# The low-weight passes of 64 channels, run on 64 rows each in two halves of the array

## The chip, the cores and the metric

One Trainium2 chip, one of its cores. The metric is the device time of one execution in microseconds (us); less is better. The kernel runs on TensorE (PE; PEld is its weight load), VectorE (DVE), ScalarE (ACT), GpSimd (POOL), with SyncE (SP) issuing nearly all DMAs.

## What is computed

A convolution stage of 18 layers, then one attention and feed-forward stage per sample. Only the first stage is touched. Each of its layers is, for 16 samples of 1024 tokens of 48 channels:

```
h = x.reshape(B, L // 4, 4 * U)                  # 256 rows of 192 channels per sample
f = einsum('blu,uv->blv', h, W1)                 # 192 -> 384
f = f - mean(f, axis=1) + ln_b
f = f * rsqrt(mean(f * f, axis=1) + 1e-3)
g = gelu(f)
s = einsum('blv,vu->blu', g, W2) + b2            # 384 -> 192
out = sigmoid(rs) * h + s * CAND_W               # then a permutation of the tokens
```

There are 2 blocks of 4 + 4 + 1 layers.

## The kernel before, in words

A layer is cut into 8 steps of two samples (512 columns), so the stage has 144 steps. The 192 input channels stand in two tiles: `xa` with 128, `xb` with the last 64 (`PB`). To keep precision with fast matmuls, data and weights are split into a high part and a low rest: `xa_h`, `xa_l`, `w1a_h`, `w1a_l`, `w1b_h`, `w1b_l`. The tile `xb_hl` holds the high part of `xb` in rows 0 to 63 and the low part in rows 64 to 127; the weight tiles `w1b_h` and `w1b_l` hold the same 64 rows of weights twice, one copy in each half. So one full matmul of `w1b_l` with `xb_hl` gives low weight times high data plus low weight times low data.

**First product of a step** (`first_product`, L546 to L566): three output tiles `t` of 128 channels, each one bank of `hidden`, each from five full matmuls on 128 rows: `w1a_h·xa_h`, `w1a_l·xa_h`, `w1b_h·xb_hl`, `w1b_l·xb_hl`, `w1a_h·xa_l` (L559, L564). `f_done` is told after each tile. Ahead of tile `t` it waits until DVE has read that bank for the step two before (`gl`).

**Second product** (`second_product`, L568 to L590): 15 more full matmuls, in the order L576 and L577 per tile (each tile waits for ACT's `g_h`), three L583, three L586 (each waits for DVE's `g_l`), three L589. PE's order is first product of step n, then second product of step n-1.

**Around it**, per step: DVE adds the results of two steps before (L405, L411, L413), takes the statistics of the three tiles (L418), forms `power` (L424); POOL raises it to -0.5 (`scale`, L487); DVE forms `shift` (L433); ACT then runs six gelus (L305) and three casts to `g_h` (L315), and DVE the three rests `g_l` (L439). ACT casts `xa_h` and `xb_hl`'s upper rows two steps ahead (L278, L282; semaphore `xh`), and POOL forms `xb_hl`'s lower rows and `xa_l` (L493, L498). The DVE order of a step is: L405, L411, L413 for step n-2; `g_l` 0 of n-1; statistics 0; `g_l` 1; statistics 1 and 2; `power`; `g_l` 2; `shift`.

**SP's queue**: loads, then after every odd step a wait for the results (`evac_a`, `evac_b`), two DMAs to the scratch tensor `swap`, a wait for these, and five DMAs back into `xa` and `xb` (L249). Four pairs of steps are in turn, so a pair that is written back is read again more than three steps later.

Of the kernel before, what the change touches and what calls it, by code (L numbers as in the profile page):

```python
# [16 lines left out]
F32 = mybir.dt.float32  # L17
F32R = mybir.dt.float32r
# [6 lines left out]
P = 128  # L25
# [4 lines left out]
PB = U4 - P  # L30
KT = U8 // P
GROUPS = BATCH // 2
PAIRS = GROUPS // 2
COLS = 2 * ROWS
# [25 lines left out]
def segments():  # L60
    out, layer = [], 0
    for block in range(BLOCKS):
        u = block * UNITS
        for unit, layers, layout, way_out in (
            (u, LEVELS, LOW_FIRST, ROR),
            (u + 1, 1, LOW_FIRST, ROL),
            (u + 1, LEVELS - 1, IN_ORDER, ROL),
            (u + 2, 1, IN_ORDER, LAST if block == BLOCKS - 1 else STAY),
        ):
            out.append(Segment(layer, layers, unit, layout, way_out))  # L70
            layer += layers
    return out, layer * GROUPS


SEGMENTS, STEPS = segments()
# [29 lines left out]
def fixed_step(n):  # L105
    segs = {k: next((s for s in SEGMENTS if s.first <= n + k < s.first + s.count), None) for k in AROUND}
    return Step(n, n % 2, n // 2, segs)


def steps():  # L110

    for n in range(STEPS):
        yield fixed_step(n)
# [17 lines left out]
def tools(nc, ctx):  # L131
    sb = lambda name, shape, dt=F32: ctx.enter_context(nc.sbuf_tensor(name, shape, dt))
    ps = lambda name, shape, dt=F32: ctx.enter_context(nc.psum_tensor(name, shape, dt))
    sem = lambda name: ctx.enter_context(nc.semaphore(name))
    return sb, ps, sem
# [9 lines left out]
def convolution(nc, ctx, early, psum, x, w1, ln_bias, w2, b2, res_scale, perm, xa, xb, raw1a, prefetch):  # L145


    sb, ps, sem = tools(nc, ctx)

    early_sb, _, _ = tools(nc, early)  # L150
# [8 lines left out]

    xa_h, xa_l = sb("xa_h", [P, 2, COLS], F32R), sb("xa_l", [P, 2, COLS], F32R)  # L160
    xb_hl = sb("xb_hl", [P, 2, COLS], F32R)
    keep_a, keep_b = sb("keep_a", [P, 2, COLS]), sb("keep_b", [PB, 2, COLS])
    part_b = sb("part_b", [PB, COLS])
    stats = sb("stats", [P, 2, KT, 2, 3])
    shifted = sb("shifted", [P, 2, KT * 2])
# [7 lines left out]
    w1a_h, w1a_l, w1b_h, w1b_l, w2a_h, w2a_l, w2b = [], [], [], [], [], [], []  # L173
# [7 lines left out]
    def of(tiles, u):  # L181

        return tiles[u // UNITS][:, u % UNITS]
# [12 lines left out]
    _, ps, _ = tools(nc, psum)  # L196
    hidden = ps("hidden", [P, 2, KT, COLS])
# [5 lines left out]
             "evac_a evac_b partb out_done").split()  # L203
    S = {n: sem("s_" + n) for n in names}
    x_in = [sem(f"s_x_in{g}") for g in range(GROUPS)]
    raw_in = [sem(f"s_raw_in{i}") for i in range(2)]

    def sync(sp):
        def load_x(b):

            src = x[b].rearrange("(R r) (C c) h -> r R C (c h)", r=2, c=2)
            for r in range(2):
                sp.dma_start(tok[:, b, :, r, :], src[r]).then_inc(x_in[b // 2], 16)

        sp.dma_start(perm_sb[:, :], perm).then_inc(S["perm_in"], 16)
        for b in range(BATCH):
            load_x(b)

        for pair in range(PAIRS):
            sp.wait_ge(S["init_a"], 4 * (pair + 1))  # L220
            sp.wait_ge(S["init_b"], 4 * (pair + 1))
            sp.sem_inc(S["landed"], LANDED)


        sp.wait_ge(S["w_hi"], 4 * NU)
        sp.wait_ge(S["w_lo"], 4 * NU)
        prefetch(sp)


        for st in steps():  # L230
            if st.slot() == 0:
                continue

            sp.wait_ge(S["evac_a"], st.n + 1)
            sp.wait_ge(S["evac_b"], st.n + 1)

            sp.wait_ge(S["landed"], LANDED * (st.pairs() + PAIRS))
            if st.seg().way_out in (STAY, LAST):

                sp.sem_inc(S["swap_out"], SWAPPED)  # L240
                sp.sem_inc(S["landed"], LANDED)
                continue
            here = bass.ds(st.pair(), 1)
            sp.dma_start(swap[0:P, :], new_a[:, :]).then_inc(S["swap_out"], 16)
            sp.dma_start(swap[P:U4, :], new_b[:, :]).then_inc(S["swap_out"], 16)

            sp.wait_ge(S["swap_out"], SWAPPED * (st.pairs() + 1))
            for k, lo, hi, tile, at in PIECES:
                sp.dma_start(  # L249
                    (xa, xb)[tile][at:at + hi - lo, here, :].rearrange("c a (q m) -> c (a q) m", q=QUARTERS),  # L250
                    swap[:, k * 2 * RUN:(k + 1) * 2 * RUN].rearrange("(q c) m -> c q m", q=QUARTERS)[lo:hi],
                ).then_inc(S["landed"], 16)
# [272 lines left out]
    def tensor(pe, meanwhile):  # L525

        pe.wait_ge(S["perm_in"], 16)
        for grp in range(GROUPS):
            pe.wait_ge(x_in[grp], 64)
            if grp >= 2:  # L530

                pe.wait_ge(S["init_a"], 2 * (grp - 1))
                pe.wait_ge(S["init_b"], 2 * (grp - 1))
            for bank, lo, hi in ((0, 0, P), (1, P, U4)):
                for c in range(2):
                    for b in range(2):
                        rows = tok[:, 2 * grp + b, c, :, :].rearrange("p r h -> p (r h)")[:, lo:hi]
                        col = (2 * c + b) * P
                        last = nc.tensor.matmul(hidden[0:hi - lo, grp % 2, bank, col:col + P], rows,
                                                perm_sb[:, :], start=True, stop=True)  # L540
                last.then_inc(S["turned"], 1)

        def first_product(st):
            n, k, u = st.n, st.slot(), st.seg().unit
            if isinstance(n, int) and n == st.seg().first:

                pe.wait_ge(S["w_hi"], 4 * (u + 1))
                pe.wait_ge(S["w_lo"], 4 * (u + 1))
            if isinstance(n, int) and n < 2:

                pe.wait_ge(S["init_a"], 2 * (GROUPS - 1 + n))
                pe.wait_ge(S["init_b"], 2 * (GROUPS - 1 + n))

            pe.wait_ge(S["xh"], 2 * n + 2)
            for t in range(KT):
                if st.since(2):

                    pe.wait_ge(S["gl"], KT * (n - 2) + t + 1)
                passes = ((w1a_h, xa_h), (w1a_l, xa_h), (w1b_h, xb_hl), (w1b_l, xb_hl), (w1a_h, xa_l))  # L559
                for i, (w, x_) in enumerate(passes):  # L560
                    if t == 0 and x_ is not xa_h:

                        pe.wait_ge(*((S["xlb"], n + 1) if x_ is xb_hl else (S["xla"], n + 1)))
                    last = nc.tensor.matmul(hidden[:, k, t, :], of(w, u)[:, t * P:(t + 1) * P], x_[:, k, :],  # L564
                                            start=i == 0, stop=i == len(passes) - 1)
                last.then_inc(S["f_done"], 1)  # L566

        def second_product(st, ahead):  # L568
            n, k, u = st.n + ahead, st.slot(ahead), st.seg(ahead).unit
            both = of(w2b, u).rearrange("p t h c -> p t (h c)")  # L570
            if st.since(1 - ahead):

                pe.wait_ge(S["evac_a"], n)
            for t in range(KT):
                pe.wait_ge(S["gh"], KT * n + t + 1)
                nc.tensor.matmul(switched[:, 0, :], of(w2a_h, u)[:, t, :], g_h[:, k, t, :], start=t == 0, stop=False)  # L576
                nc.tensor.matmul(switched[:, 0, :], of(w2a_l, u)[:, t, :], g_h[:, k, t, :], start=False, stop=False)  # L577
            if st.since(1 - ahead):

                pe.wait_ge(S["evac_b"], n)  # L580

            for t in range(KT):
                nc.tensor.matmul(switched[:, 1, :], both[:, t, :], g_h[:, k, t, :], start=t == 0, stop=False)  # L583
            for t in range(KT):
                pe.wait_ge(S["gl"], KT * n + t + 1)
                done = nc.tensor.matmul(switched[:, 0, :], of(w2a_h, u)[:, t, :], g_l[:, k, t, :], start=False, stop=t == KT - 1)  # L586
            done.then_inc(S["sa_done"], 1)
            for t in range(KT):
                done = nc.tensor.matmul(switched[:, 1, :], both[:, t, :], g_l[:, k, t, :], start=False, stop=t == KT - 1)  # L589
            done.then_inc(S["sb_done"], 1)  # L590

        for st in steps():
            first_product(st)
            if st.since(1):
                second_product(st, -1)
        meanwhile(pe, S)
        second_product(fixed_step(STEPS), -1)

    return S, Programs(sync, scalar, vector, gpsimd, tensor)


# [569 lines left out]
```

## Time and profile before

| | us |
|---|---|
| profiled execution, time | 1243.56 |
| its span (first to last instruction) | 1241.7 |
| three timed runs | 1244.2, 1247.85, 1247.93 (median 1247.85) |
| PE busy | 1185.3 (95%) |
| DVE, ACT, POOL busy | 1034.9, 925.3, 892.3 |

PE's records overlap, so busy time alone says little; the distance from the start of one matmul to the start of the next says what one costs. A row of the timeline has start, duration, engine, line, operation, and in brackets the idle time before it and what ended it. Equal neighbours are merged into one row with a count.

### The profile page before, as it was taken

How to read it: one execution, taken by the hardware profiler on the slowest of the kernel's cores; microseconds unless marked ns; L12 is line 12 of the kernel's file. 1: busy time of each engine (PE TensorE's matmuls, PEld its weight loads, DVE VectorE, ACT ScalarE, POOL GpSimd, SP SyncE). 2: the span in 40 equal slices, each digit the busy share in tenths (PEclk: the TensorE clock that was granted, in tenths of full speed). 3: DMA queues.
4: the chain of work that ended last, by engine and by line, in shares of the span. 5: the costliest groups of instructions: out<-in, count | busy, mean ns of one | idle time of the engine just before them, and what ended most of it. 6: DMA issues, size and time to landing. Idle time of an engine off the chain costs nothing. (4 is left out here: it accounts for less than half of the span.)

```text
span 1241.7 us, 18297 instructions
## 1 busy us (share of the span) xinstructions
PE 1185.3 (95%) x5774; PEld 922.2 (74%) x5774; DVE 1034.9 (83%) x2090; ACT 925.3 (75%) x1845; POOL 892.3 (72%) x807
## 2 busy tenths in 40 slices
PE   3699999999999999999999999999999999899995
PEld 3477777787877877787787878878777777566663
DVE  1688888888888888888888888888888888649996
ACT  1677878878787887878788787878777787437774
POOL 3377777777777777778787777877777777236774
PEclk8899999999999999999999999999999999859996
DMA  9124434444344443402434443445444440000111
GB/s 218 29 76 112 119 102 102 127 117 113 102 113 117 123 106 102 102 1 51 102 103 126 119 112 102 119 112 125 104 102 124 112 121 1 1 1 21 27 27 32
DMA packets 88556, 112.64 MB, mean 91 GB/s; under 512 B 25595, under 2 KB 75276, under 8 KB 88460
## 3 DMA queue, kind: packets, MB, share of 16 engines
q1 hardware_dynamic: 87196, 107.32, 33.9%
q0 software_dynamic: 1264, 4.15, 1.2%
q8 instruction: 47, 0.77, 0.3%
q14 instruction: 49, 0.40, 0.1%
HBM read 57.96 MB, written 53.48 MB: 90 GB/s over the span
## 5 line engine op out<-in xcount | busy, mean ns | idle before, releaser
L305 ACT ACTIVATE hidden<-hidden,shift,scale 128x256 f32<-128x256 f32 x864 | 430.6, 538 | 185.2 <-DVE shift L433 185.2
L487 POOL TENSOR_TENSOR scale<-power,half_power 128x6 f32<-128x6 f32 x144 | 190.7, 1325 | 185.1 <-DVE power L424 185.1
L439 DVE TENSOR_TENSOR g_l<-hidden,g_h 128x512 fp32r<-128x512 f32 x432 | 295.1, 683 | 7.2 <-ACT g_h L315 2.7
L418 DVE BATCH_NORM_STATS2 stats<-hidden 128x6 f32<-128x512 f32 x432 | 284.2, 686 | 0.0
L315 ACT CAST g_h<-hidden 128x512 fp32r<-128x512 f32 x432 | 253.4, 587 | 21.8 <-ACT hidden L305 0.4
L493 POOL TENSOR_TENSOR xb_hl<-xb,xb_hl 64x512 fp32r<-64x512 f32 x144 | 187.2, 1300 | 70.7 <-DVE shift L433 44.9
L498 POOL TENSOR_TENSOR xa_l<-xa,xa_h 128x512 fp32r<-128x512 f32 x144 | 188.5, 1309 | 11.3
L576 PE MATMUL switched<-g_h,w2a_h 128*128 128x512 f32 x432 | 174.5, 404 | 5.5 <-ACT g_h L315 5.2
L577 PE MATMUL switched<-g_h,w2a_l 128*128 128x512 f32 x432 | 172.3, 399 | 0.0
L564 PE MATMUL hidden<-xa_h,w1a_h 128*128 128x512 f32 x432 | 171.4, 397 | 0.7 <-DVE xb L355 0.7
L564 PE MATMUL hidden<-xa_h,w1a_l 128*128 128x512 f32 x432 | 171.3, 397 | 0.0
L564 PE MATMUL hidden<-xa_l,w1a_h 128*128 128x512 f32 x432 | 171.1, 396 | 0.0
L564 PE MATMUL hidden<-xb_hl,w1b_h 128*128 128x512 f32 x432 | 171.1, 396 | 0.0
L564 PE MATMUL hidden<-xb_hl,w1b_l 128*128 128x512 f32 x432 | 171.1, 396 | 0.0
L586 PE MATMUL switched<-g_l,w2a_h 128*128 128x512 f32 x432 | 127.5, 401 | 0.5
L583 PE MATMUL switched<-g_h,w2b 128*128 128x512 f32 x432 | 125.3, 399 | 0.0
L589 PE MATMUL switched<-g_l,w2b 128*128 128x512 f32 x432 | 124.9, 398 | 0.0
L433 DVE TENSOR_TENSOR shift<-shifted,scale 128x6 f32<-128x6 f32 x144 | 23.9, 166 | 111.0 <-POOL scale L487 111.0
L576 PEld LDWEIGHTS switched<-g_h,w2a_h 128*128 128x128 f32 x432 | 81.3, 188 | 47.0 <-ACT g_h L315 30.4
L505 POOL TENSOR_SCALAR keep_a<-xa,sig_a,cb_a 128x512 f32<-128x512 f32 x144 | 113.8, 790 | 0.7 <-POOL scale L487 0.7
L505 POOL TENSOR_SCALAR keep_b<-xb,sig_b,cb_b 64x512 f32<-64x512 f32 x144 | 112.7, 783 | 0.0
L768 POOL TENSOR_TENSOR rstd<-spread,half_power 128x8 f32<-128x8 f32 x32 | 60.3, 1900 | 68.9 <-DVE spread L873 68.9
(133 smaller groups left out, 1908.0 us busy)
## 6 DMA issues: line engine op xcount, KB each, us to landing
swap<-new_a SPq DMA_DIRECT2D x64, 512.0 KB, 2.8
xa<-swap SPq DMA_DIRECT2D x128, 192.0 KB, 3.2
swap<-new_b SPq DMA_DIRECT2D x64, 256.0 KB, 3.5
xb<-swap SPq DMA_DIRECT2D x64, 192.0 KB, 4.0
xa<-swap SPq DMA_DIRECT2D x64, 128.0 KB, 3.5
xb<-swap SPq DMA_DIRECT2D x64, 64.0 KB, 3.7
tok<-in_x_dram SPq DMA_DIRECT2D x32, 96.0 KB, 3.4
out_dram<-o SPq DMA_DIRECT2D x32, 96.0 KB, 2.3
```

Of the source, the lines that this page charges most:

```text
L305: nc.scalar.activation(hidden[:, k, t, :].rearrange("p (l b) -> p b l", b=2)[:, b], hidden[:, k, t, :].rearrange("p (l b) -> p b l", b=2)[ ...
L315: nc.scalar.copy(g_h[:, k, t, :], hidden[:, k, t, :]).then_inc(S["gh"], 1)
L418: nc.vector.bn_stats(stats[:, k, t, :, :].rearrange("p b s -> p (b s)"), hidden[:, k, t, :]).then_inc(S["stat"], 1)
L439: nc.vector.tensor_tensor(g_l[:, k, t, :], hidden[:, k, t, :], g_h[:, k, t, :].bitcast(F32), ALU.subtract).then_inc(S["gl"], 1)
L487: nc.gpsimd.tensor_tensor(scale[:, st.slot(), :], power[:, st.slot(), :], half_power[:, :], ALU.pow).then_inc(S["rstd"], 1)
L493: nc.gpsimd.tensor_tensor(like(xb_hl[PB:P, k, :], layout), by_group(xb, st.pair(ahead), k, layout), like(xb_hl[0:PB, k, :].bitcast(F32), l ...
L498: nc.gpsimd.tensor_tensor(like(xa_l[:, k, :], layout), by_group(xa, st.pair(ahead), k, layout), like(xa_h[:, k, :].bitcast(F32), layout), ...
L505: nc.gpsimd.tensor_scalar(like(kept[:, st.slot(), :], layout), by_group(x_, st.pair(), st.slot(), layout), sig[:, u:u + 1], cb[:, u:u + 1] ...
L564: last = nc.tensor.matmul(hidden[:, k, t, :], of(w, u)[:, t * P:(t + 1) * P], x_[:, k, :], start=i == 0, stop=i == len(passes) - 1)
L576: nc.tensor.matmul(switched[:, 0, :], of(w2a_h, u)[:, t, :], g_h[:, k, t, :], start=t == 0, stop=False)
L577: nc.tensor.matmul(switched[:, 0, :], of(w2a_l, u)[:, t, :], g_h[:, k, t, :], start=False, stop=False)
L586: done = nc.tensor.matmul(switched[:, 0, :], of(w2a_h, u)[:, t, :], g_l[:, k, t, :], start=False, stop=t == KT - 1)
```

## The change

For output tiles 0 and 1 the full matmul of `w1b_l` is taken out. In its place stand two matmuls at the head of the first product, each on 64 rows and 512 columns: one of rows 0 to 63 for tile 0, one of rows 64 to 127 for tile 1. They write different banks. They leave out low weight times low data for these two tiles. Tile 2 keeps its five full passes. Since rows 64 to 127 need the high part of `xb` there, SP copies it by DMA into a new tile `xb_twin` (64 rows of 2 KB), one copy a step. The three waits for `gl` become one at the head.

```diff
+    with ExitStack() as upper:
+        upper_sb, _, _ = tools(nc, upper)
+        xb_twin = upper_sb("xb_twin", [P, 2, COLS], F32R)
+    keep_b = sb("keep_b", [PB, 2, COLS])
...
+        def twin(m):
+            if m < STEPS:
+                sp.wait_ge(S["xh"], 2 * m + 2)
+                sp.dma_start(xb_twin[PB:P, m % 2, :].bitcast(F32), xb_hl[0:PB, m % 2, :].bitcast(F32)).then_inc(twin_in[m % 2], 16)
+        twin(0)
+        twin(1)
         sp.wait_ge(S["w_hi"], 4 * NU)
         sp.wait_ge(S["w_lo"], 4 * NU)
         prefetch(sp)
+        twin(2)
+        twin(3)
         for st in steps():
             if st.slot() == 0:
                 continue
+            twin(st.n + 3)
             sp.wait_ge(S["evac_a"], st.n + 1)
...
             sp.dma_start(swap[P:U4, :], new_b[:, :]).then_inc(S["swap_out"], 16)
+            twin(st.n + 4)
             sp.wait_ge(S["swap_out"], SWAPPED * (st.pairs() + 1))
...
             pe.wait_ge(S["xh"], 2 * n + 2)
+            if st.since(2):
+                pe.wait_ge(S["gl"], KT * (n - 1))
+            nc.tensor.matmul(hidden[:, k, 0, :], of(w1b_l, u)[0:PB, 0:P], xb_hl[0:PB, k, :], start=True, stop=False)
+            pe.wait_ge(twin_in[k], 16 * (n // 2 + 1))
+            nc.tensor.matmul(hidden[:, k, 1, :], of(w1b_l, u)[PB:P, P:2 * P], xb_twin[PB:P, k, :], start=True, stop=False)
             for t in range(KT):
-                if st.since(2):
-                    pe.wait_ge(S["gl"], KT * (n - 2) + t + 1)
                 passes = ((w1a_h, xa_h), (w1a_l, xa_h), (w1b_h, xb_hl), (w1b_l, xb_hl), (w1a_h, xa_l))
+                if t < 2:
+                    passes = ((w1a_h, xa_h), (w1a_l, xa_h), (w1b_h, xb_hl), (w1a_h, xa_l))
...
-                                            start=i == 0, stop=i == len(passes) - 1)
+                                            start=i == 0 and t == 2, stop=i == len(passes) - 1)
```

## Rows read from the trace of the kernel before

**Rows 1.** Windows: busy of PE, PEld, DVE, ACT, POOL; PEclk; DMA share; GB/s.

```profile
78.00:1068.00 990.00, 988.49 (x4220) 785.06 (x4218) 864.23 (x1689) 788.08 (x1543) 766.67 (x703) 1.00 0.40 102
```

**Rows 2.** Groups by line, 300:900 us: busy, mean ns, idle before, releaser.

```profile
L433 DVE TENSOR_TENSOR shift<-shifted,scale 128x6 f32<-128x6 f32 x85 | 14.1, 166 | 65.1 <-POOL scale L487 65.1
```

**Rows 3.** Timeline of PE, first product of one step.

```profile
600.36 0.40 PE L564 MATMUL hidden<-xa_h,w1a_h 128*128 128x512 f32 x1
...
603.86 0.40 PE L576 MATMUL switched<-g_h,w2a_h 128*128 128x512 f32 x1
```

**Rows 4.** Timeline of all engines, one step, shift to shift.

```profile
599.73 0.17 DVE L433 TENSOR_TENSOR shift<-shifted,scale 128x6 f32<-128x6 f32 x1 [0.77 <-POOL scale L487]
600.56 0.68 DVE L411 TENSOR_TENSOR part_b<-keep_b,switched 64x512 f32<-64x512 f32 x1
602.52 0.59 ACT L315 CAST g_h<-hidden 128x512 fp32r<-128x512 f32 x1
603.21 0.68 DVE L439 TENSOR_TENSOR g_l<-hidden,g_h 128x512 fp32r<-128x512 f32 x1
604.03 0.59 ACT L315 CAST g_h<-hidden 128x512 fp32r<-128x512 f32 x1
605.03 0.40 PE L577 MATMUL switched<-g_h,w2a_l 128*128 128x512 f32 x1
605.07 0.67 ACT L282 CAST xb_hl<-xb 64x512 fp32r<-64x512 f32 x1
606.73 0.17 DVE L433 TENSOR_TENSOR shift<-shifted,scale 128x6 f32<-128x6 f32 x1 [0.77 <-POOL scale L487]
607.56 0.68 DVE L411 TENSOR_TENSOR part_b<-keep_b,switched 64x512 f32<-64x512 f32 x1
```

**Rows 5.** Timeline of all engines, the convolution's first steps.

```profile
53.01 0.36 SPq L637 DMA_DIRECT2D raw1a<-in_perm_t_dram  x1
53.67 1.89 DVE L418 BATCH_NORM_STATS2 stats<-hidden 128x6 f32<-128x512 f32 x3
55.59 0.17 DVE L424 SCALAR_TENSOR_TENSOR power<-stats,floor 128x6 f32<-128x6 f32 x1
60.02 0.58 ACT L315 CAST g_h<-hidden 128x512 fp32r<-128x512 f32 x1
60.64 0.69 DVE L439 TENSOR_TENSOR g_l<-hidden,g_h 128x512 fp32r<-128x512 f32 x1 [0.22 <-ACT g_h L315]
61.01 0.63 PE L577 MATMUL switched<-g_h,w2a_l 128*128 128x512 f32 x1
```

**Rows 6.** Timeline of PE, second stage: 128 and 64 rows alternating.

```profile
1199.29 0.33 PE L954 MATMUL turned_ps<-raw1a,xa 128*128 128x128 f32 x1
1199.55 0.27 PE L955 MATMUL turned_ps<-raw1a,xb 64*128 64x64 f32 x1
1199.75 0.44 PE L1053 MATMUL norm_ps<-raw1a,norm 128*128 128x128 f32 x2
...
1200.03 0.38 PE L1053 MATMUL norm_ps<-raw1a,norm 128*128 128x128 f32 x2
...
1200.13 0.27 PE L1053 MATMUL norm_ps<-raw1a,norm 128*128 128x128 f32 x1
1200.34 0.24 PE L1061 MATMUL small<-spread_v,mix_t 49*49 49x48 f32 x1
```

**Rows 7.** Timeline of PE, second stage: 49 rows, halves alternating.

```profile
1202.35 1.10 PE L1086 MATMUL mixed<-gmat,norm_t 49*128 49x48 f32 x16 [0.31 <-issue]
```

**Rows 8.** DMA issues, whole run: count, KB each, median us to landing.

```profile
swap<-new_a SPq DMA_DIRECT2D x64, 512.0 KB, 2.8
xb<-swap SPq DMA_DIRECT2D x64, 192.0 KB, 4.0
perm_sb<-in_perm_dram SPq DMA_DIRECT2D x1, 64.0 KB, 2.0
```

**Rows 9.** SP's waits, 300:900 us: total us, times, longest.

```profile
SPq L237 <- DVE new_b L413: 315.6, 40, 13.9
```

More of the change, by code:

```diff
@@ L161, in convolution @@
     xb_hl = sb("xb_hl", [P, 2, COLS], F32R)
-    keep_a, keep_b = sb("keep_a", [P, 2, COLS]), sb("keep_b", [PB, 2, COLS])
+    keep_a = sb("keep_a", [P, 2, COLS])
+    with ExitStack() as upper:
+        upper_sb, _, _ = tools(nc, upper)
+        xb_twin = upper_sb("xb_twin", [P, 2, COLS], F32R)
+    keep_b = sb("keep_b", [PB, 2, COLS])
     part_b = sb("part_b", [PB, COLS])
@@ L205, in convolution @@
     x_in = [sem(f"s_x_in{g}") for g in range(GROUPS)]
+    twin_in = [sem(f"s_twin{i}") for i in range(2)]
     raw_in = [sem(f"s_raw_in{i}") for i in range(2)]
@@ L245, in sync @@
             sp.dma_start(swap[P:U4, :], new_b[:, :]).then_inc(S["swap_out"], 16)
+            twin(st.n + 4)
             sp.wait_ge(S["swap_out"], SWAPPED * (st.pairs() + 1))
```

## The prediction

> **What bounds the kernel now.** I read the windows first: in the convolution's steady stretch PE is busy 988.49 of 990 us, at a granted clock of 1.00, which is the 2.4 GHz level [rows 1]. Busy time alone proves little, so the PE timeline next: the 15 matmuls of a first product start from 600.36 to 603.86, 3.50 us, so one takes 0.233 us start to start, and a step of 30 takes 7.00 us [rows 3]. PE is a bound.
>
> Is it the only one? In the groups, DVE's one notable wait is `shift` for POOL's `scale`, 65.1 us over 85 steps, 0.77 us a step [rows 2]; so DVE never stands long for PE. I then followed the all-engine timeline round. Loop A: `shift` at 599.73, gelus and casts on ACT, third cast of `g_h` ends at 604.03 + 0.59 = 604.62, L577 starts at 605.03, the second product runs out, `part_b` starts at 607.56, which is 7.83 us. From a `part_b` (600.56) to the next `shift` (606.73) DVE and POOL need another 6.17. Together 14.00 us for two steps, again 7.00 each, without a single matmul of a first product in it [rows 4]. Has it slack? From the cast's end to L577 it takes 0.41 us here; in the first steps, where PE stood waiting for just this cast, it takes 61.01 - 60.60 = 0.41 as well [rows 4, 5]. So loop A has none worth naming. Loop B is `shift`, second cast (ends 603.11), `g_l` 1 (603.21), statistics, `power`, POOL, `shift`: the cast-to-`g_l` gap is 0.10 where a certain wait shows 0.04 (60.60 to 60.64), so 0.06 slack a step [rows 4, 5]. A shorter first product therefore buys next to nothing; a longer one costs in full, since PE has no idle time.
>
> **The change, part by part.** The removed full pass of tiles 0 and 1 is two pitches, 0.467 us a step [rows 3]; two half passes come in. If they run side by side, they take one pitch and a bit, and the gross gain is 0.233.
>
> *Changing between 128 and 64 rows.* No row of the convolution shows it, but the second stage does. Transposes on 128 rows without a change follow each other in 1200.13 - 1200.03 = 0.10 to 0.11 us. From the last of them to a matmul on 49 rows it is 0.21 (1200.13 to 1200.34): 0.095 more. The first after a change is followed later too: 1199.75 to 1200.41 - 0.38 - 0.11 = 1199.92, that is 0.165 against 0.11, so 0.055 more, as its weight load is no longer hidden. Both together, 0.15, are what the alternating rows show (128 to 64 rows: 1199.29 to 1199.55, 0.26 against 0.11; back: 0.20 after a matmul of half the columns) [rows 6]. The change makes two such switches a step: into the pair and out of it. The waits are 2 x 0.095 = 0.19. Of the exposed loads I take 0.035 each, since 512 columns at 2.4 GHz are 0.213 and so 0.02 of the pitch of 0.233 is already something other than columns; upper end 0.055 each. So 0.07 to 0.11.
>
> The Trainium skill, TensorEngine Tiling (Array Packing), section Key Properties, says that changing the tiling mode drains the engine, while going from tile to tile within a mode does not. It speaks against this change, and the rows on alternating row counts agree with it; without it the sum below would be minus 0.23 a step instead of a plus, and the loops would decide.
>
> *Second half behind the first.* Nothing shows two 512-column matmuls in different halves. The nearest rows are 49-row matmuls that alternate between the halves, 16 of them in 1.10 - 0.27 = 0.83 us, 0.055 apart [rows 7], too short to tell an overlap from a quick succession. Lower end 0; 0.055 if the second weight load follows the first; 0.233 (a pitch of its own) if they don't run side by side, which is a rival. They use disjoint rows and different banks, so I take side by side, and 0.03.
>
> The Trainium skill, TensorE: Matmul & The Clock Gate, section on packing small matmuls, gives a speedup of 3.07 for four row tiles of 32 with 512 columns. By that, two halves would take clearly less than two pitches; no run here shows it.
>
> PE per step: 0.19 + 0.07 + 0.03 - 0.233 = +0.06 us (ends: 0.19 + 0.07 - 0.233 = +0.03; 0.19 + 0.11 + 0.055 - 0.233 = +0.12). Over 144 steps +8.2 us (3.9 to 17.6).
>
> *The copies, steady.* ACT's cast of `xb_hl` ends at 605.74 [rows 4] and serves the first product that starts two steps after the next one, at 600.36 + 14.0 = 614.4 [rows 3, 4]. That leaves 8.6 us; landings take 2.0 to 4.0 [rows 8]. Hidden; without that cover it would be about 3 us a step. On SP's queue `twin(n+3)` stands ahead of the wait for the results, and `twin(n+4)` behind the two swap writes and ahead of the wait for them and the five reads back. SP has time: 315.6 us of 600 are spent waiting at L237 [rows 9]. The cast that `twin(n+4)` waits for ends while those writes are still under way, so the reads back are late by one issue (0.36 us [rows 5]), and they have over three steps. Cost 0; a read back that came late would stop ACT's cast and everything after it. The one `gl` wait at the head is always met: the second product just ahead on PE waits for the same count. Tiles told later by 0.06 meet a DVE that reads them behind its own order. Cost 0.
>
> *The copies, start.* Here is no cover. `twin(0)` stands behind the four waits for the last transposed inputs; SP's next DMA today goes out at 53.01 [rows 5]. The copy then goes out at about 53.0 and lands 2.8 later (2.0 to 4.0 [rows 8]), at 55.8. PE stands at the second half pass of step 0 until then, with 13 matmuls behind it: 0.13 + 12 x 0.233 gives a last start at about 59.0, statistics end near 60.1, and `power` comes at 60.1 instead of 55.59 [rows 5]. All later work hangs on it: +4.5 us (3.7 to 5.7), once.
>
> **Sum.** +8.2 + 4.5 = +12.7 us (7.6 to 23.3). Against the profiled execution (1243.56; span 1241.7, 1.9 around it) that is 1256.3. The median of the timed runs, 1247.85, lies 4.3 higher, the lowest run 0.6 higher; on the median it would be 1260.5. I forecast the middle, 1258; range of this case alone 1251 to 1271.
>
> **Rivals.**
> *One after the other.* The halves don't overlap. Then the pair costs a pitch more, 0.06 + 0.2 = +0.26 us a step or more: 144 x 0.26 to 0.32 + 4.5 = +42 to +51, 1286 to 1298. For it: no row shows an overlap. Against: disjoint rows and banks.
>
> *The switch is free at 512 columns*, because a long matmul gives the 64-row loads time to go ahead. PE falls to 6.77 a step, then waits at L576 for the third cast, and loop A keeps the step at 7.00. Only the start remains: -1 to +4.5, 1243 to 1251. Against: in the alternating rows the 0.095 stands after matmuls of different lengths alike [rows 6].
>
> *Faster.* As before, and loop A does give way: PE that waits at L576 with loads ready reaches L577 and so `part_b` sooner, down to loop B's slack of 0.06 a step. Then 144 x 0.06 = -8.6, +4.5 or less at the start: -4 to -8, 1236 to 1242. It decides once both switches and the offset cost under 0.233 less 0.06. For it: PE's wait for that cast may hide a few hundredths. Against: the equal 0.41 [rows 4, 5].
>
> **How the numbers follow.** Forecast 0.53, one after the other 0.16, switch free 0.18, faster 0.13. About 0.3% (3.7 us) is what a measurement of this kernel can tell from no change. Faster by more: the faster rival, 0.13. Within: 0.14 of the free switch and 0.03 of the forecast's low edge, 0.17. Slower: the rest, 0.50 + 0.16 + 0.04 = 0.70. The range leaves out most of the serial case and the lower part of the faster one: 1242 to 1280.
>
> **What would show it.** In the new trace: between the last L589 and the first half pass about 0.31 to 0.33 us instead of 0.233, the two halves' starts under 0.06 apart, and again about 0.3 more from the pair to the first full matmul; a step of 7.06. Starts of the halves 0.2 or more apart mean the serial rival; a step of 7.00 with PE idle at L576 for `g_h` means the free switch; less than 6.97 with DVE's `part_b` right behind `new_a` means the faster one. `power` of step 0 near 60.1 shows the start. The forecast is wrong if the clock falls in a steady stretch, or if `twin_in` stops PE in steady steps.

## The result, and the profile after

The changed kernel takes 1262.76 us (median of four runs, 1255.67 to 1264.61) where the kernel before takes 1247.89 (1244.2 to 1249.08): ratio 1.0133, 95% interval 1.0084 to 1.0181. It is slower by about 15 us, 0.8% to 1.8% by the interval; 1258 was forecast, in a range of 1242 to 1280. The profiled execution took 1261.06 us.

The page of the changed kernel (span, PE's busy time) and the windows of its steady stretch, with the columns of [rows 1]:

```profile
span 1259.3 us, 18441 instructions
PE 1203.1 (96%) x5774; PEld 892.3 (71%) x5774; DVE 1040.0 (83%) x2090; ACT 925.7 (74%) x1845; POOL 890.7 (71%) x807
```

```profile
78.00:1068.00 990.00, 989.88 (x4174) 745.57 (x4173) 857.37 (x1669) 781.90 (x1530) 760.69 (x696) 1.00 0.48 121
```

PE is full at the same granted clock of 1.00 (the 2.4 GHz level), and gets through 4174 matmuls in the stretch instead of 4220 [rows 1]. So the loss is on PE. Its timeline for one step, which answers to [rows 3]:

```profile
599.91 0.39 PE L599 MATMUL switched<-g_h,w2a_h 128*128 128x512 f32 x1
...
602.70 0.86 PE L612 MATMUL switched<-g_l,w2b 128*128 128x512 f32 x3
603.49 0.49 PE L576 MATMUL hidden<-xb_hl,w1b_l 64*128 64x512 f32 x1
603.50 0.50 PE L578 MATMUL hidden<-xb_twin,w1b_l 64*128 64x512 f32 x1
603.93 0.50 PE L587 MATMUL hidden<-xa_h,w1a_h 128*128 128x512 f32 x1
604.27 0.39 PE L587 MATMUL hidden<-xa_h,w1a_l 128*128 128x512 f32 x1
...
607.02 0.39 PE L599 MATMUL switched<-g_h,w2a_h 128*128 128x512 f32 x1
```

From L599 to L599 it is 7.11 us, before 7.00. A pitch is the distance from the start of one full matmul to the start of the next, 0.233 us in [rows 3]. The last L612 starts at 603.16 (the group's end, 603.56, less one duration of 0.40), so the way into the pair of half passes is 0.33 us instead of a pitch. The two halves start 0.01 apart or less: they do run side by side. From the pair to the next full matmul it is 0.43, and from that one to the following 0.34. These four distances are 1.11 us together (603.16 to 604.27), where four full matmuls took 0.93: the switches and their loads cost more than the pass that was saved. The twelve distances from 604.27 to 607.02 are 0.229 on average instead of 0.233, which gives a part back.

The weight loads of the same stretch (PEld) show where the longer distances come from:

```profile
603.49 0.18 PEld L576 LDWEIGHTS hidden<-xb_hl,w1b_l 64*128 64x128 f32 x1 [0.37 <-issue]
...
603.93 0.19 PEld L587 LDWEIGHTS hidden<-xa_h,w1a_h 128*128 128x128 f32 x1 [0.25 <-issue]
604.03 0.19 PEld L587 LDWEIGHTS hidden<-xa_h,w1a_l 128*128 128x128 f32 x1
```

The load for the matmul at 604.27 starts at 604.03, 0.24 us ahead of it, while the matmul before it still runs. The load of the pair and that of the first full matmul behind it start only with their matmuls, at 603.49 and 603.93: they are exposed.

The start, timeline of all engines, beside [rows 5]:

```profile
52.52 1.16 SPq L234 DMA_DIRECT2D xb_twin<-xb_hl  x2
54.85 0.79 PE L578 MATMUL hidden<-xb_twin,w1b_l 64*128 64x512 f32 x1 [4.41 <-DMA xb_twin<-xb_hl]
...
61.05 0.17 DVE L442 SCALAR_TENSOR_TENSOR power<-stats,floor 128x6 f32<-128x6 f32 x1
```

PE stands for the first copy for 4.41 us, and `power` of step 0 comes at 61.05 instead of 55.59, 5.5 us later. Some of this comes back at once, as the first three `shift` rows show, first before, then after the change:

```profile
57.29 0.17 DVE L433 TENSOR_TENSOR shift<-shifted,scale 128x6 f32<-128x6 f32 x1 [1.45 <-POOL scale L487]
...
73.45 0.17 DVE L433 TENSOR_TENSOR shift<-shifted,scale 128x6 f32<-128x6 f32 x1 [0.77 <-POOL scale L487]
```

```profile
62.75 0.17 DVE L451 TENSOR_TENSOR shift<-shifted,scale 128x6 f32<-128x6 f32 x1 [1.45 <-POOL scale L505]
...
76.68 0.17 DVE L451 TENSOR_TENSOR shift<-shifted,scale 128x6 f32<-128x6 f32 x1 [0.77 <-POOL scale L505]
```

The lag falls from 5.46 to 3.23 us. In the trace of before, a stretch at the 1.2 GHz level falls into these steps. In the trace after it comes earlier, into the wait for the first copy and the matmuls right behind it, which is part of the 5.5 us: they follow each other every 0.43 us (from 56.59 to 57.02). The windows of 61 to 67.8 us, before and after, and of 54 to 58 us after, have PEclk in the same place as above:

```profile
61.00:67.80 6.80, 6.26 (x15) 4.46 (x14) 3.76 (x9) 5.54 (x12) 5.32 (x5) 0.50 0.00 0
```

```profile
61.00:67.80 6.80, 4.52 (x18) 2.80 (x17) 3.41 (x9) 5.29 (x11) 5.47 (x5) 1.00 0.09 20
```

```profile
54.00:58.00 4.00, 3.15 (x7) 2.23 (x8) 0.32 (x1) 0.00 (x0) 0.00 (x0) 0.50 0.46 110
```

The copies in the steady steps: the DMA issues (columns of [rows 8]) and SP's waits, 300 to 900 us (columns of [rows 9]), after the change:

```profile
xb_twin<-xb_hl SPq DMA_DIRECT2D x144, 128.0 KB, 2.2
```

```profile
SPq L234 <- ACT xb_hl L300: 299.2, 85, 6.7
...
SPq L267 <- DMA swap<-new_b: 2.2, 3, 1.0
```

A copy lands 2.2 us after its issue. SP now waits mostly for ACT's cast. By the time it asks for the `swap` writes they have landed but for 2.2 us in 600; before, it waited 121.5 us for them. No idle time in front of a steady half pass is laid to the copy.

### The profile page after: what moved, and what is told of

Same layout as the page of the kernel before. It is cut to its first block and busy times, and to the rows that moved or that the text cites. A ratio compares the mean times of both kernels' runs of the same rounds, so it can differ in the third digit from the quotient of the medians.

```text
span 1259.3 us, 18441 instructions
## 1 busy us (share of the span) xinstructions
PE 1203.1 (96%) x5774; PEld 892.3 (71%) x5774; DVE 1040.0 (83%) x2090; ACT 925.7 (74%) x1845; POOL 890.7 (71%) x807
## 5 line engine op out<-in xcount | busy, mean ns | idle before, releaser
L587 PE MATMUL hidden<-xa_h,w1a_h 128*128 128x512 f32 x432 | 186.1, 431 | 0.0
L599 PE MATMUL switched<-g_h,w2a_h 128*128 128x512 f32 x432 | 171.7, 398 | 4.5 <-ACT g_h L333 4.5
L587 PE MATMUL hidden<-xa_l,w1a_h 128*128 128x512 f32 x432 | 168.5, 390 | 0.0
L612 PE MATMUL switched<-g_l,w2b 128*128 128x512 f32 x432 | 125.0, 398 | 0.0
L587 PEld LDWEIGHTS hidden<-xa_h,w1a_h 128*128 128x128 f32 x432 | 81.1, 188 | 47.7 <-issue 35.9
L296 ACT CAST xa_h<-xa 128x512 fp32r<-128x512 f32 x144 | 92.9, 645 | 14.8 <-SPq L228 7.6
```

## The experiments

The step of each kernel is read from its `shift` instructions between 300 and 900 us: time from the first to the last, by their number less one. The changed kernel's row, as the view of one line gives it (count, durations, first and last start):

```profile
L451 DVE TENSOR_TENSOR shift<-shifted,scale x84: 165/166/168, 304.1 to 894.0; 128x6 f32<-128x6 f32 x84
```

That is 589.9 / 83 = 7.11 us. Where only one time is given, it is of one execution, and executions of one kernel differ by several us (those of the kernel before range from 1235.69 to 1249.08), so the step decides.

**The order alone.** Both passes stay at the head, on 128 rows, without a copy.

```diff
-            if m < STEPS:
+            if False:
...
-nc.tensor.matmul(hidden[:, k, 0, :], of(w1b_l, u)[0:PB, 0:P], xb_hl[0:PB, k, :], start=True, stop=False)
-pe.wait_ge(twin_in[k], 16 * (n // 2 + 1))
-nc.tensor.matmul(hidden[:, k, 1, :], of(w1b_l, u)[PB:P, P:2 * P], xb_twin[PB:P, k, :], start=True, stop=False)
+pe.wait_ge(S["xlb"], n + 1)
+nc.tensor.matmul(hidden[:, k, 0, :], of(w1b_l, u)[:, 0:P], xb_hl[:, k, :], start=True, stop=False)
+nc.tensor.matmul(hidden[:, k, 1, :], of(w1b_l, u)[:, P:2 * P], xb_hl[:, k, :], start=True, stop=False)
```

> The two passes stay at the head of the first product, with the one wait for gl, but on all 128 rows of xb_hl again; the copy and its wait are gone. Everything of the change but the switch of rows and the copy. Theory (the two switches between 128 and 64 rows cost the time): step of 7.00 us as before, first power near 55.6, time about 1248 as before. Rival (the new order and the single gl wait cost it): step near 7.11. Rival (the copy costs it): also 7.00, so the next run is needed.

```profile
L451 DVE TENSOR_TENSOR shift<-shifted,scale x86: 165/166/168, 302.0 to 898.5; 128x6 f32<-128x6 f32 x86
```

596.5 / 85 = 7.02 us; 1241.57 us. The order and the single wait for `gl` don't cost the steady time. The first `power` came at 59.14, later than expected, though no copy was made: the first matmul of the convolution started at 54.07 in this run instead of 50.41, so a few us at the start differ from run to run.

**The copy alone.** As above, with the copy and the wait kept in front of the second pass, which doesn't read it.

> As the run before, with 128 rows, but the copy into xb_twin is made and TensorE waits for it ahead of the second pass, which does not read it. Theory: the copy is hidden in the steady steps (7.00 us) and costs only at the start, first power near 61 instead of 55.6, so about 1248 + 3 to 5.5. Rival (the copies, their wait or SP's queue cost the steady time): step near 7.11 and about 1263.

```profile
L451 DVE TENSOR_TENSOR shift<-shifted,scale x86: 165/166/168, 302.5 to 898.0; 128x6 f32<-128x6 f32 x86
```

```profile
55.50 0.79 PE L579 MATMUL hidden<-xb_hl,w1b_l 128*128 128x512 f32 x1 [3.65 <-DMA xb_twin<-xb_hl]
```

595.5 / 85 = 7.01 us; 1247.74 us. In the steady steps the copies are hidden; at the start PE stands 3.65 us for them. With these two runs only the 64 rows are left to explain the longer step.

**Both passes in one half.**

```diff
-            if m < STEPS:
+            if False:
...
-pe.wait_ge(twin_in[k], 16 * (n // 2 + 1))
-nc.tensor.matmul(hidden[:, k, 1, :], of(w1b_l, u)[PB:P, P:2 * P], xb_twin[PB:P, k, :], start=True, stop=False)
+nc.tensor.matmul(hidden[:, k, 1, :], of(w1b_l, u)[0:PB, P:2 * P], xb_hl[0:PB, k, :], start=True, stop=False)
```

> Both passes on rows 0 to 63, so they cannot run at once; no copy, no start cost. Theory (two switches, halves at once): the two starts lie 0.21 to 0.32 us apart instead of 0.003, the step grows by as much, to 7.32 to 7.43, and the time is about 1248 + 144 x 0.32 to 0.43 = 1294 to 1310. If the halves in the changed kernel gained nothing by running at once, the step would stay at 7.11 and the time at 1257 to 1263.

```profile
600.95 0.49 PE L576 MATMUL hidden<-xb_hl,w1b_l 64*128 64x512 f32 x1
601.28 0.38 PE L577 MATMUL hidden<-xb_hl,w1b_l 64*128 64x512 f32 x1
```

```profile
L451 DVE TENSOR_TENSOR shift<-shifted,scale x81: 165/166/167, 306.8 to 893.0; 128x6 f32<-128x6 f32 x81
```

The passes start 0.33 us apart instead of 0.01, and the step is 586.2 / 80 = 7.33 us; 1285.59 us. Running side by side is worth 0.22 us a step, about a pitch. (The time lies under the expected 1294: the estimate put the loss on all 144 steps, of which the last six, set by DVE, lose nothing, and started from the median of 1248 where the profiled execution of before took 1243.56.)

**Two pairs within one stay on 64 rows.** A stay is what PE runs between a switch to 64 rows and the switch back. Each half pass is issued twice.

> The changed kernel with each half pass issued twice, two pairs within one stay on 64 rows (it adds the low term twice, so the output differs). Theory (the price lies in the two switches, a pair itself costs about a pitch): step of 7.11 + 0.21 to 0.24 = 7.32 to 7.35, second pair 0.21 to 0.24 after the first. Rival (every half pass carries its own price, switches or not): 0.4 more, 7.5.

```profile
602.00 0.49 PE L576 MATMUL hidden<-xb_hl,w1b_l 64*128 64x512 f32 x1
602.00 0.50 PE L578 MATMUL hidden<-xb_twin,w1b_l 64*128 64x512 f32 x1
602.34 0.38 PE L579 MATMUL hidden<-xb_hl,w1b_l 64*128 64x512 f32 x1
...
602.67 0.51 PE L589 MATMUL hidden<-xa_h,w1a_h 128*128 128x512 f32 x1
```

```profile
L451 DVE TENSOR_TENSOR shift<-shifted,scale x81: 165/166/168, 306.8 to 895.1; 128x6 f32<-128x6 f32 x81
```

The step is 588.3 / 80 = 7.35 us, 0.25 more than with one pair: a further pair costs about one pitch, and the rest of the price is paid once per stay. The distance of the pairs was missed: 0.34 instead of 0.21 to 0.24, while the last pair is followed after 0.32 instead of 0.43. The loads (PEld) explain both:

```profile
602.00 0.18 PEld L576 LDWEIGHTS hidden<-xb_hl,w1b_l 64*128 64x128 f32 x1 [0.37 <-issue]
...
602.11 0.19 PEld L579 LDWEIGHTS hidden<-xb_hl,w1b_l 64*128 64x128 f32 x1
```

The first pair's load is exposed again and stands in the 0.34. The second pair's load starts 0.23 us ahead of its matmul, so it is hidden, and behind that pair only the wait of the switch is left: 0.32 is a pitch and 0.09.

**The first copies early.** The changed kernel with `twin(0)` and `twin(1)` moved ahead.

```diff
...
         for pair in range(PAIRS):
             sp.wait_ge(S["init_a"], 4 * (pair + 1))
             sp.wait_ge(S["init_b"], 4 * (pair + 1))
             sp.sem_inc(S["landed"], LANDED)
-        twin(0)
-        twin(1)
+            if pair == 0:
+                twin(0)
+                twin(1)
```

> The changed kernel with the first two copies issued right after the first pair of inputs is in, ahead of SP's waits for the other three pairs. Theory: TensorE no longer stands at the second half pass of step 0; first power near 56 instead of 61.05, steps stay at 7.11; time 2 to 5 us below the changed kernel, so 1258 to 1261 where that is 1263. If the start were not on the path, the time would not move.

```profile
34.58 1.58 SPq L229 DMA_DIRECT2D xb_twin<-xb_hl  x2
...
55.33 0.17 DVE L442 SCALAR_TENSOR_TENSOR power<-stats,floor 128x6 f32<-128x6 f32 x1
```

The stall is gone and `power` comes at 55.33; the step stays at 7.11 us. Against the kernel before the ratio is 1.0099 (1.0059 to 1.0138), the changed kernel's was 1.0133. The difference of the two, 0.34% or 4.2 us, fits the expected 2 to 5, but their intervals overlap. In the traces the first `shift` comes 5.7 us sooner than in the changed kernel (57.02, 62.75) and the last one 2.6 us (1079.27, 1081.87): without the stall, the stretch at the 1.2 GHz level falls into the steps behind it again (PEclk 0.51 from 61 to 67.8 us), as before the change. So in these traces the early copies gain 2.6 us of the stall's 4.41.

**No low-weight pass at all for tiles 0 and 1.** This tests the claim that a shorter first product would buy nothing.

> Leaves out both low-weight passes of tiles 0 and 1 (and the copies), so the two switches and two pitches are gone and TensorE has 28 matmuls a step. Theory (loop A, which holds no first product, has no slack): step 6.95 to 7.00 us, TensorE waits at the third cast of g_h, time within about 8 us of before. Rival (TensorE alone sets the step, and only the switches spoil the change): 28 x 0.233 = 6.53 us, and about 65 us off the time.

```profile
602.40 0.59 ACT L333 CAST g_h<-hidden 128x512 fp32r<-128x512 f32 x1
...
603.11 0.67 DVE L457 TENSOR_TENSOR g_l<-hidden,g_h 128x512 fp32r<-128x512 f32 x1
603.92 0.59 ACT L333 CAST g_h<-hidden 128x512 fp32r<-128x512 f32 x1
...
604.56 0.19 PEld L596 LDWEIGHTS switched<-g_h,w2a_h 128*128 128x128 f32 x1 [0.68 <-ACT g_h L333]
604.56 0.50 PE L596 MATMUL switched<-g_h,w2a_h 128*128 128x512 f32 x1 [0.24 <-ACT g_h L333]
...
604.90 0.40 PE L597 MATMUL switched<-g_h,w2a_l 128*128 128x512 f32 x1
```

```profile
L451 DVE TENSOR_TENSOR shift<-shifted,scale x85: 165/166/169, 304.9 to 894.2; 128x6 f32<-128x6 f32 x85
```

589.3 / 84 = 7.02 us and 1246.02 us: two of 30 matmuls are gone, and not a hundredth of a us a step is gained. PE stands at the third cast of `g_h`, as expected, and L597 follows the cast's end (604.51) by 0.39. Loop B is not what holds the step: its `g_l` 1 (603.11) starts 0.12 us after its cast's end (602.99), where a certain wait takes 0.04 [rows 5], so it has slack left.

**The same, with DVE's order loosened.**

```diff
-            if st.since(1):
-                low_g(st, -1, 1)
             moment(st, 1)
             moment(st, 2)
             spreads(st)
             if st.since(1):
+                low_g(st, -1, 1)
                 low_g(st, -1, 2)
```

> As the run before (both passes left out), and VectorE takes g_l 1 after power, into its wait for scale, instead of between the statistics. That takes up to 0.6 us out of its way from part_b to shift. Theory: loop A falls by 0.34 to 0.6 us per two steps or more, to 13.4 to 13.66, so the step goes to 6.7 to 6.83, as a shorter first product now pays. Rival (loop A is not what held the step): no change against the run before.

```profile
L451 DVE TENSOR_TENSOR shift<-shifted,scale x89: 165/166/168, 305.9 to 895.6; 128x6 f32<-128x6 f32 x89
```

```profile
DVE new_a L423 <- PE switched L605: 21.2, 80, 0.5
```

589.7 / 88 = 6.70 us, 1192.75 us, 53 less than the run before with the same matmuls. The new order shortens both loops; as loop B had slack in the run before, loop A was what held the step. The wait (300 to 900 us: total, times, longest) shows DVE standing for PE now; in the kernel before it is 0.3 us in all.

**That order in the kernel before.** The same four lines, nothing else.

> The kernel before with that other order on VectorE alone. Theory: TensorE with 30 matmuls is the one bound that is left, so steps stay at 6.93 to 7.00; the last six steps, 7.6 us long and set by VectorE, get shorter; 2 to 12 us off the time. Rival (the new order brings a wait of its own, for the third tile of the first product or for g_l on TensorE): 7.0 or more, and no gain.

```profile
600.64 1.28 DVE L439 TENSOR_TENSOR g_l<-hidden,g_h 128x512 fp32r<-128x512 f32 x2
602.09 0.17 DVE L433 TENSOR_TENSOR shift<-shifted,scale 128x6 f32<-128x6 f32 x1 [0.17 <-POOL scale L486]
602.55 0.69 DVE L405 TENSOR_TENSOR new_a<-keep_a,switched 128x512 f32<-128x512 f32 x1 [0.29 <-PE switched L585]
```

```profile
L433 DVE TENSOR_TENSOR shift<-shifted,scale x86: 165/166/168, 302.8 to 895.1; 128x6 f32<-128x6 f32 x86
```

592.3 / 85 = 6.97 us, and 1231.73 us against 1244.11, ratio 0.9905 (0.9878 to 0.9932). It is faster than both kernels. 2 to 12 us were expected; 12.4 came between the medians, 8.0 between the profiled executions. DVE's wait for `scale` falls from 0.77 to 0.17 us, since `g_l` 1 now lies in it, and DVE waits for PE instead.

**That order in the changed kernel.**

> The changed kernel with the other order on VectorE (g_l 1 after power). Theory: TensorE alone sets its step, so loosening the loop changes nothing there: 7.10 to 7.11 us; only the last six steps (7.6 us, VectorE's) fall, to about 7.34, so 1 to 3 us less than the changed kernel, 1258 to 1262. Rival (part of the changed kernel's loss lies in the loop through VectorE): 7.05 or less, 1252 or less.

```profile
L451 DVE TENSOR_TENSOR shift<-shifted,scale x84: 165/166/168, 304.7 to 896.4; 128x6 f32<-128x6 f32 x84
```

591.7 / 83 = 7.13 us, 1265.19 us, ratio 1.0162 (1.0145 to 1.0178). No part of the changed kernel's loss lies in the loop through DVE. The last steps did get shorter, as expected: the last two `shift` are 7.31 us apart (1075.72, 1083.03) instead of 7.57 (1074.30, 1081.87). But the other steps are 0.02 longer, why was not found out, and the time shows no gain: the interval overlaps that of the changed kernel. With loose loops on both sides the price of the change is 7.13 - 6.97 = 0.16 us a step.

## Why the forecast held, and which of its terms did not

**The bound and the loops.** Held: PE and a loop that holds no first product bound the kernel at once. Leaving two matmuls out gained nothing, and the same edit with a shorter way through DVE gained 0.32 us a step. The equal 0.41 us from the cast's end to L577 [rows 4, 5] had said so; a certain wait at full clock takes 0.39, so the slack was 0.02 at most. This rules out the faster rival.

**The switch.** The wait on the way in was taken from the second stage as 0.095 and measured 0.33 - 0.233 = 0.10. The rival of a free switch falls. That the halves run side by side, which no row of before could show, held; the rival of one after the other falls, as the run with both in one half gives its price of 0.22.

**The exposed loads were mis-sized.** Taken as 0.035 each, at most 0.055, from transposes of the second stage [rows 6]. Measured after the switch back: 0.34 - 0.233 = 0.11 us. From the pair to the full matmul it is 0.43, of which a pitch of 0.233 and the wait of 0.10 leave another 0.10, the pair's own load. Together 0.21 instead of 0.07. The trace of before had a nearer row than the one that was used: a matmul of the same shape in the convolution, right after PE had stood waiting, timeline of PE:

```profile
59.15 0.50 PE L576 MATMUL switched<-g_h,w2a_h 128*128 128x512 f32 x1 [1.62 <-ACT g_h L315]
...
59.49 0.40 PE L577 MATMUL switched<-g_h,w2a_l 128*128 128x512 f32 x1
```

L577 follows 0.34 later, at a granted clock of 1.00, so 0.11 over the pitch. The Trainium skill, TensorE: Matmul & The Clock Gate, section LDWEIGHTS (loading the stationary operand), puts a load in ns at its columns divided by 1.2; for 128 columns that is an estimate of 107 ns. The 0.10 to 0.11 us that the convolution shows exposed agree with it; the row of a load lasts longer, 0.18 to 0.19 us.

**The offset of the halves** was taken as 0.03 and is under 0.01. The Trainium skill, TensorE: Matmul & The Clock Gate, Part 3 on packing small matmuls, gives about 4 ns per further tile; the trace, with 0.01 us or less, agrees.

**What wasn't foreseen.** The other 26 matmuls of a step take less, 0.229 to 0.232 instead of 0.233, so some 0.06 us a step comes back. About half of that comes without the change too: with 30 full matmuls and a loosened DVE order a step is 6.97 us, 0.232 each. Why it varies by these hundredths is open.

The step's sum was +0.06 (0.03 to 0.12) and is +0.11: 0.21 - 0.07 more for the loads, 0.03 less for the offset, 0.06 less for the rest. That it still lies in its range is partly luck, as two of the misses took back part of the first; with loose loops on both sides the price is 0.16, outside it.

**The copies.** Steady cost 0 held. One detail was wrong: `twin(n+4)` doesn't end while the `swap` writes are under way but after they have landed, as SP's wait for them fell from 121.5 to 2.2 us in 600. Nothing behind SP's queue noticed. At the start +4.5 was forecast for `power`, +5.5 came. The copy was there sooner than forecast (54.85 instead of 55.8), but the forecast had all matmuls behind it at 0.233: from 54.85 to the last start at 59.89 they took 5.04 us instead of 3.2, mostly as the clock had fallen to the 1.2 GHz level while PE stood. Of the 5.5, 2.2 were gone two steps later, where before has its own stretch at that level. What stays is 3.2, under the forecast's 3.7 to 5.7; neither stretch was foreseen.

**The sum.** About 137 steps of +0.11 (the last six, set by DVE, hide it) and +3.2 from the start are 18.3 us. In the traces the last `shift` comes 15.8 us later (1066.10, 1081.87), as some steps lose less; the second stage, which the change doesn't touch, adds 1.8. The profiled executions differ by 17.5, the medians by 14.9. Forecast were 12.7.

## What to carry to other kernels

A saved matmul is worth something only if the engine that runs it is the only bound: trace the loop that returns to the same instruction without passing through the engine, and compare its tightest hand-over with one where the wait is certain. Before putting matmuls on half of the rows, set the pass that is saved against two switches: here one pair a stay loses, while each further pair in the same stay costs only a pitch. Take the price of an exposed load from a matmul of the same shape that follows a stall, not from smaller ones elsewhere.

## What the runs showed of the hardware that was not expected

Two 64-row matmuls in different halves start within 0.01 us of each other, weight loads included. A second pair in the same stay lengthens the step by 0.25 us, about a pitch, and its load starts 0.23 us ahead of its matmul, while the first pair still runs in the same halves. A change between 128 and 64 rows costs about 0.10 us of waiting and 0.11 us of exposed load here, each way. And while PE stood 4.41 us for a copy the granted clock fell, to 0.50: the first matmuls behind the wait followed each other every 0.43 us instead of 0.23.
